# First-bucket neighbour rows of the edge stage by indirect DMA, three of seven slot one-hots on GpSimd

**Profiler page.** One profiled execution on the slowest core, in us unless ns is written; L12 is line 12 of the kernel. 1 busy time (PEld: TensorE's weight loads), 2 busy tenths in 40 slices (PEclk: granted clock), 3 DMA queues, 4 the chain that ended last, 5 costly groups with the idle time before them and its releaser, 6 DMA issues. The chain is left out here.

```text
span 2889.8 us, 79361 instructions
## 1 busy us (share of the span) xinstructions
PE 2646.0 (92%) x29930; PEld 2215.5 (77%) x29930; DVE 2538.2 (88%) x2937; ACT 1598.0 (55%) x2680; POOL 153.2 (5%) x416
## 2 busy tenths in 40 slices
PE   5778774799999989999889999999999999999998
PEld 4666663566666667888578888888888888888887
DVE  8999997699999966777689999999999999999998
ACT  1111112388888850000667777777777777777776
POOL 1000000000000000000001010100101010101011
PEclk8888896799999989999999999999999999999999
DMA  2000000043344328887044444444444444445442
GB/s 76 3 3 3 3 3 2 39 164 160 160 165 165 159 80 280 272 272 252 14 128 113 114 114 112 115 112 115 111 114 112 114 112 113 114 113 114 112 114 63
DMA packets 167251, 325.55 MB, mean 113 GB/s; under 512 B 34946, under 2 KB 133386, under 8 KB 167178
## 3 DMA queue, kind: packets, MB, share of 16 engines
q1 hardware_dynamic: 165306, 324.00, 38.3%
q10 hardware_dynamic: 1872, 0.59, 0.1%
HBM read 241.42 MB, written 83.11 MB: 112 GB/s over the span
## 5 line engine op out<-in xcount | busy, mean ns | idle before, releaser
L1736 PE MATMUL pD<-nega,pick 128*128 128x128 bf16 x7203 | 798.0, 220 | 8.4 <-DVE pick L1588 8.4
L1739 PE MATMUL pD<-gp,pick 128*128 128x128 bf16 x7203 | 795.6, 219 | 0.0
L1752 PE MATMUL pAg<-msg,put 128*128 128x512 f32 x2401 | 644.9, 408 | 1.5 <-DVE msg L1609 1.5
L1736 PEld LDWEIGHTS pD<-nega,pick 128*128 128x128 bf16 x7203 | 498.4, 98 | 77.9 <-issue 67.5
L1823 ACT ACTIVATE msg<-pD 128x896 fp32r<-128x896 f32 x343 | 315.8, 921 | 398.8 <-PE pD L1739 398.8
L1739 PEld LDWEIGHTS pD<-gp,pick 128*128 128x128 bf16 x7203 | 504.4, 98 | 0.0
L1752 PEld LDWEIGHTS pAg<-msg,put 128*128 128x128 f32 x2401 | 425.7, 189 | 80.5 <-issue 1.8
L1605 DVE TENSOR_TENSOR msg<-pD,msg 128x896 fp32r<-128x896 f32 x343 | 374.4, 1091 | 122.9 <-ACT msg L1823 122.9
L1596 DVE TENSOR_TENSOR put<-iotaF,slotA 128x896 fp32r<-128x896 f32 x343 | 371.2, 1082 | 0.0
L1609 DVE SCALAR_TENSOR_TENSOR msg<-pD,msg 128x896 fp32r<-128x896 f32 x343 | 370.3, 1080 | 0.0
L1260 ACT ACTIVATE b_area<-b_pA 128x1024 bf16<-128x1024 f32 (+1 forms) x364 | 311.0, 884 | 85.3 <-PE b_pA L1191 83.8
(11 more groups left out here) (204 smaller groups left out, 2446.2 us busy)
## 6 DMA issues: line engine op xcount, KB each, us to landing
pick<-slot_rows SPq DMA_DIRECT2D x686, 224.0 KB, 3.5
adj<-b_area SPq DMA_DIRECT2D x84, 896.0 KB, 3.6
g_ring<-adj SPq DMA_DIRECT2D x84, 512.0 KB, 4.4
g_ring<-adj SPq DMA_DIRECT2D x84, 384.0 KB, 4.0
out<-e_res SPq DMA_DIRECT2D x48, 64.0 KB, 2.6
slot_rows<-rowS SPq DMA_DIRECT2D x98, 12.2 KB
adj<-b_area SPq DMA_DIRECT2D x7, 224.0 KB, 2.7
g_ring<-adj SPq DMA_DIRECT2D x7, 128.0 KB, 2.2
```

Source lines behind the costliest of these rows:

```text
L1736: nc.tensor.matmul(pD[p][:, k, :], pick[c][:, k * P:(k + 1) * P], nega[q][:, t, :], start=t == 0, stop=False)
L1739: last = nc.tensor.matmul(pD[p][:, k, :], pick[c][:, COLS + k * P:COLS + (k + 1) * P], gp[:, c * CH + k, t, :], start=False, stop=t == 2)
L1752: last = nc.tensor.matmul(pAg[q][:, :, :, :].rearrange("p t v d -> p (t v d)"), put[p][:, k, :], msg[p][:, k, :, :, :].rearrange("p t v d ...
```

**Old kernel.**

| | before |
|---|---|
| time, median of 3 runs | 2888.91 us |
| profiled execution, time / span | 2891.55 / 2889.8 us |
| granted TensorE clock, mean | 0.958 |
| PE, DVE, ACT, POOL busy | 2646.0, 2538.2, 1598.0, 153.2 us |
| edge stage | from about 1450 us to the end |
| DMA | 325.55 MB, 167251 packets |

**Computes.**

```python
edge_index = jnp.stack([src, dst])        # the layer below takes row 0 (src) as its centre
# layer 0: two normalised convolutions, x = x + L0(relu(layernorm(x)))
...
h = jnp.maximum(_layernorm(x), 0.0)       # features of layer 1
# layer 1: dst_ = edge_index[0], src_ = edge_index[1]
h = features @ W_neigh.T + b_neigh
h_src = h[src_]
edge_feats = jnp.abs(h[dst_] - h_src)
new_h = jnp.concatenate([h_src, edge_feats], -1) @ W_edge.T + b_edge
seg_sum = segment_sum(new_h, dst_);  cnt = segment_sum(1, dst_)
s = (h + seg_sum) / jnp.maximum(cnt, 1.0)
x = x + jnp.concatenate([features, s], -1) @ W_lin.T + b_lin
```

**Change tried.** The "h" stage also stores every pair of `hv` blocks to a table in DRAM, with its own copy `hr` for the remainders. In the edge stage the first bucket of each chunk no longer gets the three matmuls with `gp`: GpSimd fetches its 128 neighbour rows with an indirect DMA into `hd`, and VectorE adds them to `pD` once the first four buckets of the gather are done. VectorE makes four of the seven slot one-hots, GpSimd the other three. GpSimd's per-block work comes after the fifth chunk of the next block. Some semaphores are merged, and the degree counts use a smaller buffer.

```diff
+    hrows = nc.dram_tensor("node_rows", (NB * P, D), f32, kind="Internal").ap()
 # h stage
                         def first(u):
-                            wait(dve, h_lo, u - 2)
+                            wait(dve, h_rem, u - 2)
+                            wait(dve, h_dma[u % 3], u // 3 * 16)
...
-                            nc.vector.tensor_tensor(hv[u % 3][:, 0:n, :], hv[u % 3][:, 0:n, :],
+                            nc.vector.tensor_tensor(hr[u % 3][:, 0:n, :], hv[u % 3][:, 0:n, :],
...
+                    @block.gpsimd
+                        nc.gpsimd.iota(first_row[:, :], pattern=[[CH * P, NCH]], base=-1, ...)
+                    @block.sync
+                        for u in range(NU):
+                            sp.wait_ge(h_hv, u + 1)
+                            sp.dma_start(hrows[2 * u * P:(2 * u + pair(u)) * P, :].rearrange("(n p) d -> p n d", p=P),
+                                         hv[u % 3][:, 0:pair(u), :]).then_inc(h_dma[u % 3], 16)
 # edge stage, GpSimd                      (DK = G = 4)
+                        def one_hot_slots(n):
+                            a, c = n // NCH, n % NCH
+                            q, p = a % 2, n % 2
+                            wait(pool, e_sum, n - 1)
+                            pool.wait_ge(e_slot, a + 1)
+                            for k in range(DK, CH):
+                                last = nc.gpsimd.tensor_scalar(put[p][:, k, :], iotaF[:, :],
+                                                               slotA[q][:, c * CH + k:c * CH + k + 1], None,
+                                                               ALU.is_equal)
+                            last.then_inc(e_putp, 1)
+                        def gather(n):
+                            a, c = n // NCH, n % NCH
+                            pool.wait_ge(e_idx, a + 1)
+                            wait(pool, e_add, n - 1)
+                            nc.gpsimd.indirect_dma_start(
+                                hd[n % 2][:, :], None, hrows,
+                                bass.IndirectOffsetOnAxis(ap=idx[a % 2][:, c:c + 1], axis=0)).then_inc(e_hd[n % 2], 16)
                         with pool.If(flag > 0):
-                            for a in range(NB):
-                                own_part(a, a % 2)
+                            gather(0)
+                            gather(1)
+                            one_hot_slots(0)
+                            for n in range(NB * NCH):
+                                if n + 1 < NB * NCH:
+                                    one_hot_slots(n + 1)
+                                if n + 2 < NB * NCH:
+                                    gather(n + 2)
+                                if n >= NCH and n % NCH == 4:
+                                    own_part(n // NCH - 1, (n // NCH - 1) % 2)
+                            own_part(NB - 1, (NB - 1) % 2)
 # edge stage, VectorE
                         def one_hot_slots(a, c, q):
-                                put[p][:, :, :], iotaF[:, :].unsqueeze(1).to_broadcast([P, CH, P]),
+                                put[p][:, 0:DK, :], iotaF[:, :].unsqueeze(1).to_broadcast([P, DK, P]),
...
+                        def indices(a, q):
+                            wait(dve, e_add, (a - 1) * NCH)
+                            nc.vector.scalar_tensor_tensor(
+                                out=idx[q][:, :], in0=tab[:, 0:NB:CH, 1, ds(a, 1)].rearrange("p c o -> p (c o)"),
+                                scalar=1.0, in1=first_row[:, :], op0=ALU.max, op1=ALU.add).then_inc(e_idx, 1)
+                        def neighbours(a, c, q):
+                            p = (q + c) % 2
+                            dve.wait_ge(e_half, a * NCH + c + 1)
+                            dve.wait_ge(e_hd[p], (a * NCH + c - p) * 8 + 16)
+                            nc.vector.tensor_tensor(pD[p][:, 0, :], pD[p][:, 0, :], hd[p][:, :],
+                                                    ALU.add).then_inc(e_add, 1)
                             for c in range(NCH):
                                 low(a, c, q)
+                                ahead(neighbours, c + 1)
                                 ahead(one_hot_nodes, c + 2)
                                 ahead(one_hot_slots, c + 1)
+                                if c == 2 and not last:
+                                    indices(a + 1, 1 - q)
 # edge stage, TensorE: gather
                             for k in range(CH):
+                                if k == G:
+                                    last.then_inc(e_half, 1)
                                 for t in range(3):
                                     nc.tensor.matmul(pD[p][:, k, :], pick[c][:, k * P:(k + 1) * P],
-                                                     nega[q][:, t, :], start=t == 0, stop=False)
+                                                     nega[q][:, t, :], start=t == 0, stop=k == 0 and t == 2)
+                                if k == 0:
+                                    continue
 # total waits for e_putp too; ScalarE: first_parts
                             act.wait_ge(e_gath, a * NCH + c + 1)
+                            act.wait_ge(e_add, a * NCH + c + 1)
```

More of the change, by code:

```diff
@@ L1300, in gnn @@
             gp = sb("gp", [P, NB, 3, D], bf16, ch)
+            first_row = sb("first_row", [P, NCH], f32, ch)
             Y0 = hT[:, :].rearrange("p (n d) -> p n d", d=D)
@@ L1308, in gnn @@
                 hv = [sb(f"h_hv{i}", [P, 2, D], f32, ci) for i in range(3)]
+                hr = [sb(f"h_hr{i}", [P, 2, D], f32, ci) for i in range(3)]
                 pX = [ps(f"h_px{i}", [P, GC], ci) for i in range(2)]
                 pF = [ps(f"h_pf{i}", [P, 2, 4, D], ci) for i in range(3)]
-                h_mv, h_std, h_rstd, h_nmr, h_xr, h_tr, h_xt, h_mm, h_hv, h_z, h_y0, h_y1, h_hi, h_rem, h_mid, h_lo = (
-                    sem("h_" + n) for n in ("mv", "std", "rstd", "nmr", "xr", "tr", "xt", "mm", "hv", "z", "y0", "y1",
-                                            "hi", "rem", "mid", "lo"))
+                h_mv, h_std, h_rstd, h_nmr, h_xr, h_tr, h_xt, h_mm, h_hv, h_y0, h_y1, h_hi, h_rem, h_mid, h_lo, h_dma0, h_dma1, h_dma2, h_row = (
+                    sem("h_" + n) for n in ("mv", "std", "rstd", "nmr", "xr", "tr", "xt", "mm", "hv", "y0", "y1",
+                                            "hi", "rem", "mid", "lo", "dma0", "dma1", "dma2", "row"))
+                h_dma = (h_dma0, h_dma1, h_dma2)
                 NU = -(-NB // 2)
@@ L1350, in first @@
                             nc.vector.tensor_tensor(xN[:, 2 * u:2 * u + n, :], xN[:, 2 * u:2 * u + n, :],
-                                                    pF[u % 3][:, 0:n, 1, :], ALU.add).then_inc(h_z, 1)
+                                                    pF[u % 3][:, 0:n, 1, :], ALU.add)
                             nc.vector.tensor_tensor(Y0[:, 2 * u:2 * u + n, :], pF[u % 3][:, 0:n, 2, :],
@@ L1358, in middle @@
                             dve.wait_ge(h_hi, u + 1)
-                            nc.vector.tensor_tensor(hv[u % 3][:, 0:n, :], hv[u % 3][:, 0:n, :],
+                            wait(dve, h_lo, u - 2)
+                            nc.vector.tensor_tensor(hr[u % 3][:, 0:n, :], hv[u % 3][:, 0:n, :],
                                                     gp[:, 2 * u:2 * u + n, 0, :], ALU.subtract).then_inc(h_rem, 1)
@@ L1364, in low @@
                             dve.wait_ge(h_mid, u + 1)
-                            nc.vector.tensor_tensor(gp[:, 2 * u:2 * u + n, 2, :], hv[u % 3][:, 0:n, :],
+                            nc.vector.tensor_tensor(gp[:, 2 * u:2 * u + n, 2, :], hr[u % 3][:, 0:n, :],
                                                     gp[:, 2 * u:2 * u + n, 1, :], ALU.subtract).then_inc(h_lo, 1)
@@ L1374, in _ @@
                         dve.wait_ge(h_lo, NU)
-                        dve.wait_ge(h_z, NU)
                         dve.wait_ge(h_y0, NU)
@@ L1404, in _ @@
                                 mul(u)
+                    @block.gpsimd
+                    def _(pool):
+                        nc.gpsimd.iota(first_row[:, :], pattern=[[CH * P, NCH]], base=-1, channel_multiplier=0,
+                                       allow_small_or_imprecise_dtypes=True).then_inc(h_row, 1)
+                        pool.wait_ge(h_row, 1)
+                    @block.sync
+                    def _(sp):
+                        for u in range(NU):
+                            sp.wait_ge(h_hv, u + 1)
+                            sp.dma_start(hrows[2 * u * P:(2 * u + pair(u)) * P, :].rearrange("(n p) d -> p n d", p=P),
+                                         hv[u % 3][:, 0:pair(u), :]).then_inc(h_dma[u % 3], 16)
+                        for i in range(3):
+                            sp.wait_ge(h_dma[i], len(range(i, NU, 3)) * 16)
                     @block.scalar
@@ L1434, in mid @@
                             act.wait_ge(h_rem, u + 1)
-                            nc.scalar.activation(gp[:, 2 * u:2 * u + n, 1, :], hv[u % 3][:, 0:n, :],
```

(45 more changed lines are left out.)

**Outcome.** The edit cost 8.5% of the run time.

| | before | after |
|---|---|---|
| time, median | 2887.56 us (2884.75 to 2895.73, 4 runs) | 3136.09 us (3131.68 to 3138.95, 4 runs) |
| ratio, 95% interval | | 1.0854 [1.0828, 1.0881] |
| profiled execution, time / span | 2891.55 / 2889.8 us | 3131.68 / 3129.9 us |
| granted TensorE clock, mean | 0.958 | 0.931 |
| PE, DVE, POOL busy | 2646.0, 2538.2, 153.2 us | 2685.3, 2500.4, 1177.4 us |

The kernel became 8.5% slower. Each chunk has one slot one-hot on VectorE, so the last row gives the pace: 1200 / 290 = 4.14 us a chunk before, 1200 / 248 = 4.84 us after. Over 343 chunks the difference of 0.70 us is 240 us, nearly the whole loss of 3136 - 2888 = 248 us. The stage begins no later: its first matmul is at 1455.3 us, and was at 1458.2 us.

A forecast was written before the change was run, and what follows sets the result against it. The prediction took TensorE to bound the edge stage and summed 2889 - 57 (matmuls) + 10 (per-block delay) + 4 (row table's stores and first gather) = 2846 us, range 2828 to 2925 us.

The forecast's parts named there:

- TensorE sets the pace, and three fewer matmuls give 57 us: Edge stage: TensorE is the limit; dropping 3 of 42 matmuls saves 0.167 us a chunk, 57 us over 343 chunks.
- VectorE falls from 3.7 to 3.5 us a chunk: Edge stage, VectorE: loses about 0.4 us of one-hots, gains a 0.29 us addition, staying under TensorE's new 3.88 us period.
- GpSimd has about 2.8 us a chunk: Edge stage, GpSimd: three one-hots at most 0.46 us each, a DMA issue guessed at 1 us, 0.4 us old work.
- Some 4 us are left to issue and land the rows, a small store lands in 2.6 us, and that fits: Edge stage, indirect DMA: rows asked for almost 1.5 periods ahead, leaving some 4 us after the one-hots; fits, but narrowly.
- The per-block work only delays a fetch, 0.2 us a block: GpSimd, once a block: 2.8 us of per-block work ahead of a gather delays it, adding 0.2 us a block, 10 us.
- The way to the other side: rows land late and VectorE waits at the addition, 2990 us: Edge stage: slow indirect DMA or GpSimd and VectorE blocking each other adds 0.3 us a chunk; any slower outcome 0.22.
- 4 us for the row table's stores and the first fetch: Start of the edge stage: the row table's stores and the first gather add 4 us.

**Why the prediction was wrong.**

The main cause of the 8.5% is the order of the work in GpSimd's queue: with that order changed in two places, and no work taken away, 223 of the 248 us came back. The changed kernel puts in front of each fetch, and in front of the per-block counts, three one-hots that may only start when a slot sum is done. So two things that other engines need come late.

- **The counts.** VectorE's reciprocal for the last block stands after the fourth chunk; GpSimd makes its counts only after that fourth chunk is summed, three one-hots are made and a fetch is issued. VectorE stood still 189.7 us, 3.9 us a block. Putting such a delay into the kernel before, by five scratch one-hots and a later start of the per-block work, took it from 2888 to 3126 us, 238 us more. In the changed kernel, moving the counts two chunks earlier gave back 118 us, and 75 us where the fetch had been moved already.
- **The fetch.** Issuing the indirect DMA before the one-hots instead of behind them gave 148 us with the counts late and 105 us with them early. The two causes cover each other: while VectorE stands at the reciprocal, late rows land unnoticed, and with the counts early its wait for rows rose from 101.7 to 256.6 us. Together the two changes of order gave 223 us, from 3136 to 2913 us.
- **The load.** What is left goes with GpSimd's amount of work. With both orders changed and everything still done, the kernel took 2913 us, 0.7% over the kernel before in the same round; without the fetch (the counts early, a constant added in place of the rows) it took 2832 us, and with the fetch but all one-hots on VectorE 2861 us. In this order of taking things away the steps add up to the 248 us: -56 us for the matmuls with the one-hots moved, +81 us for the fetch beside the one-hots, +223 us for the order of the work. Taken away in another order the shares would differ.

Step by step:

- *TensorE sets the pace, and three fewer matmuls give 57 us.* The gain is right: undisturbed chunks follow each other at 3.88 us, and without the fetch, the counts early, the time fell by 56 us with TensorE busy throughout. But in the changed kernel TensorE did not set the pace, as it was busy for 349 of 400 us.
- *VectorE falls from 3.7 to 3.5 us a chunk.* Too much: by its own terms 3.7 - 0.4 + 0.29 is 3.6. The two terms were right: the addition took 0.30 us (0.29 forecast) and the four one-hots 0.67 to 0.72 us (0.68 forecast). Between 1600 and 2800 us VectorE was busy 3.79 us a chunk before, 3.67 us in the changed kernel and 3.82 us with both orders changed. What wasn't counted is that its other work grew: its node one-hots took 681 ns before and 865 ns with both orders changed.
- *GpSimd has about 2.8 us a chunk.* Too low. A one-hot took 0.60 us at the median where I had taken at most 0.46 us, and the issue 1.03 us, near the guess of 1 us, with 0.17 us before it. With 0.4 us for the per-block work that is some 3.4 us of a period of 3.88 us.
- *Some 4 us are left to issue and land the rows, a small store lands in 2.6 us, and that fits.* This is one of the two steps that failed. In 134 of 343 chunks it did not fit: the addition wanted the rows 3.7 us after the start of the issue at the median, and had them after 4.4 us. The one-hots before the issue took 1.8 us, and they had first waited for the slot sum. Moving the issue in front of them gave 148 us, or 105 us with the counts early, where the forecast had nothing for it.
- *The per-block work only delays a fetch, 0.2 us a block.* This is the other step that failed. The forecast had 10 us for it, and moving the counts gave 118 us, or 75 us with the fetch first. I asked whom the per-block work keeps from starting, not who waits for its result. In the kernel before, the reciprocal waited 0.3 us in all; there GpSimd made the counts as soon as VectorE had the degree, after the second chunk. The diff moved them into GpSimd's fifth step, while the reciprocal kept its place after the fourth chunk.
- *The way to the other side: rows land late and VectorE waits at the addition, 2990 us.* It named the late rows and gave all slower outcomes together 22%; it did not have the wait for the counts, and its time is 146 us under the 3136 us measured. It took 0.3 us a chunk, and the loss was 0.70 us. With the counts early, so that the late fetch was left, the kernel took 3018 us.
- *4 us for the row table's stores and the first fetch.* No run shows this cost: the stage's first matmul came 2.9 us earlier than before, and its first slot sum 3.3 us earlier.

The cost of a stop can be more than its length. In the stop at the counts that the timeline of the changed kernel shows, after 3.7 us without matmuls the next 5.5 us ran at a mean granted clock of 0.69, between TensorE's two levels of 1.2 and 2.4 GHz, so a chunk that takes 3.9 us took 5.5. In the kernel before, the clock was 1.00 in the same stretch of time.

That GpSimd and VectorE lengthen each other shows in one pair of rows, from the timeline of the kernel with both orders changed (L1644 is VectorE's node one-hots, L1609 GpSimd's three slot one-hots, L1652 VectorE's four):

```profile
1917.53 1.20 DVE L1644 TENSOR_SCALAR pick<-pick,idCol 128x1792 bf16<-128x1792 bf16 x1
1917.61 2.68 POOL L1609 TENSOR_SCALAR put<-iotaF,slotA 128x128 fp32r<-128x128 f32 x3
1918.65 0.67 DVE L1652 TENSOR_TENSOR put<-iotaF,slotA 128x512 fp32r<-128x512 f32 x1
...
1929.02 1.78 POOL L1609 TENSOR_SCALAR put<-iotaF,slotA 128x128 fp32r<-128x128 f32 x3
...
1931.61 0.68 DVE L1644 TENSOR_SCALAR pick<-pick,idCol 128x1792 bf16<-128x1792 bf16 x1
```

Side by side L1644 and L1609 take 1.20 and 2.68 us, apart 0.68 and 1.78 us. The Trainium skill, page "SBUF — State Buffer", section "SBUF: two separate sides", says that two sides take turns on one pair of ports, each holding it for a whole instruction: GpSimd, and VectorE in a two-port mode or, against a GpSimd operation that reads SBUF, with two inputs from SBUF. These rows agree: VectorE's 0.52 us more is less than one GpSimd one-hot, and GpSimd's 0.90 us more is less than the two VectorE operations beside it. How much of the remaining 81 us it makes was not measured by itself: the kernel with the one-hots on GpSimd and no fetch had node one-hots of 787 ns, and it lost nothing.

The issue of a fetch is longer beside some of VectorE's work too. With both orders changed it stands beside the messages (L1679):

```profile
1920.31 1.07 DVE L1679 SCALAR_TENSOR_TENSOR msg<-pD,msg 128x896 fp32r<-128x896 f32 x1
1920.46 1.03 POOL L1618 DMA_INDIRECT hd<-node_rows,idx  x1 [0.17 <-issue]
```

With the fetch alone on GpSimd it stands beside VectorE's seven slot one-hots (L1649), and takes 1.66 us:

```profile
1915.16 1.08 DVE L1649 TENSOR_TENSOR put<-iotaF,slotA 128x896 fp32r<-128x896 f32 x1
1915.40 1.66 POOL L1618 DMA_INDIRECT hd<-node_rows,idx  x1 [2.84 <-DVE pD L1665]
```

What lengthens it there no run takes apart.

For the fetch, the Trainium skill, page "DMA: Bandwidth & Descriptors", section "Anatomy of one DMA — SWDGE (gpsimd) path", gives about 2.0 us of fixed cost; by its formula a transfer of 64 KB is an estimated 2.15 us. With the fetch alone on GpSimd a landing took 3.6 us at the median from the start of an issue that itself took 1.57 us on average, which leaves about 2.0 us; so that trace agrees if the issue is counted apart. The fetches that came late in the changed kernel do not agree: they took 3.3 us at the median from the end of the issue to the addition.

**What to carry to other kernels.**

When work is added to an engine that was nearly idle, list every result of it that another engine waits for, and put those first in its order; what waits for a late event (here a slot sum) goes last. An engine that is moved from 10% to 70% busy in step with the others, as GpSimd was here (and to 94% with both orders changed), is no longer spare: look for bursts in it, such as work once a block, that another engine will wait for. When one stop is taken away, look for a second that it had covered before pricing the first.

**What the runs showed of the hardware.**

- The issue of an indirect DMA of 128 rows of 512 B held GpSimd for 1.03 us where VectorE made no slot one-hots at the same time (164 issues between 1600 and 2400 us with both orders changed), and for 1.66 us at the median beside VectorE's seven slot one-hots (180 issues, the fetch alone on GpSimd). From start of issue to landing it took 2.6 us at the least, 3.4 and 3.6 us at the median in the two runs whose profiles give it, and up to 6.8 us.
- A 128x128 f32 comparison with a per-partition scalar took GpSimd 0.59 us at the least and 0.60 us at the median, more than its 128x128 addition of two tensors (0.46 us).
- An idle stretch of 3.7 us on TensorE was followed by a chunk at a mean granted clock of 0.69, and the clock was back at 1.00 in the chunk after it.
